# Shorter expert dispatch on VectorE in a four-layer attention and mixture-of-experts kernel

**Profile.** One profiled execution on the slowest core, in us unless ns is written; L12 is line 12 of the kernel. 1 busy time (PEld: TensorE's weight loads), 2 busy tenths in 40 slices (PEclk: granted clock), 3 DMA queues, 4 the chain that ended last, 5 costly groups with the idle time before them and its releaser, 6 DMA issues. The chain is left out here.

```text
span 2567.6 us, 52818 instructions
## 1 busy us (share of the span) xinstructions
PE 1885.7 (73%) x16257; PEld 1299.3 (51%) x16257; DVE 1682.2 (66%) x4786; ACT 1394.9 (54%) x3150; POOL 1398.4 (54%) x1485
## 2 busy tenths in 40 slices
PE   7999998986546561677767478777777629999993
PEld 4555556764434451445544334444444427777772
DVE  5888886865434442455555458888888637887773
ACT  5777764645333431444444067777777417777760
POOL 4555560102434345356556637878787736776665
PEclk9999998988766755788888578979888659999995
DMA  5000000002101001555544511111110036777757
GB/s 115 3 0 0 0 1 1 0 16 81 51 29 35 26 33 57 151 146 147 142 137 136 209 21 66 51 47 52 47 62 25 29 122 214 227 230 230 228 170 300
DMA packets 169830, 233.59 MB, mean 91 GB/s; under 512 B 60032, under 2 KB 131957, under 8 KB 162190
## 3 DMA queue, kind: packets, MB, share of 16 engines
q1 hardware_dynamic: 142446, 172.32, 22.4%
q0 software_dynamic: 26880, 52.27, 6.1%
q10 hardware_dynamic: 288, 6.42, 0.6%
HBM read 155.37 MB, written 79.23 MB: 91 GB/s over the span
## 5 line engine op out<-in xcount | busy, mean ns | idle before, releaser
L2688 POOL DMA_INDIRECT expert_out<-moe_yr,moe_to x448 | 475.4, 1061 | 341.7 <-DVE moe_yr L2667 223.9
L1565 POOL DMA_INDIRECT expert_rows<-d_row,d_pos x392 | 381.1, 972 | 355.7 <-issue 163.5
L2603 ACT ACTIVATE moe_ah<-moe_hps,moe_w 128x512 f32<-128x512 f32 (+1 forms) x336 | 229.9, 684 | 256.5 <-PE moe_hps L2553 181.0
L2644 DVE TENSOR_TENSOR moe_hl<-moe_ah,moe_hh 128x512 fp32r<-128x512 f32 (+1 forms) x336 | 232.9, 698 | 171.4 <-ACT moe_hh L2608 108.9
L1782 PE MATMUL scales_ptps<-ident,scales_pr 113*128 113x113 f32 x512 | 110.0, 319 | 124.1 <-DVE scales_sc L1880 81.7
L2551 PE MATMUL moe_hps<-moe_xh,moe_w 128*128 128x512 f32 (+1 forms) x336 | 142.4, 424 | 48.3 <-DMA moe_w<-moe_split 32.4
L550 POOL TENSOR_TENSOR window_pr<-window_pr,window_rc 113x392 f32<-113x392 f32 x128 | 109.1, 852 | 106.8 <-DVE window_rc L494 106.7
L1782 PEld LDWEIGHTS scales_ptps<-ident,scales_pr 113*128 113x128 f32 x512 | 67.9, 163 | 179.2 <-DVE scales_sc L1880 95.3
L2563 PE MATMUL moe_yps<-moe_hh,moe_w 128*128 128x512 f32 (+1 forms) x336 | 152.5, 454 | 2.7 <-issue 0.9
L2539 PE MATMUL moe_xps<-ident,moe_xb 128*128 128x128 f32 x448 | 79.3, 306 | 95.5 <-DMA moe_xb<-expert_rows 91.1
L2564 PE MATMUL moe_yps<-moe_hl,moe_w 128*128 128x512 f32 (+1 forms) x336 | 138.7, 413 | 0.0
(11 more groups left out here) (290 smaller groups left out, 5391.8 us busy)
## 6 DMA issues: line engine op xcount, KB each, us to landing
moe_w<-moe_split SPq DMA_DIRECT2D x56, 1026.5 KB
moe_xb<-expert_rows SPq DMA_DIRECT2D x112, 264.0 KB
moe_w<-moe_split SPq DMA_DIRECT2D x56, 449.5 KB
c_yy<-expert_out SPq DMA_DIRECT2D x28, 448.0 KB
final_yy<-expert_out SPq DMA_DIRECT2D x28, 448.0 KB
expert_out<-moe_yr,moe_to POOLq DMA_INDIRECT x448
X<-in_x SPq DMA_DIRECT2D x32, 196.0 KB
expert_rows<-d_row,d_pos POOLq DMA_INDIRECT x392
```

The costliest lines, as they stand in the source:

```text
L1565: pool.indirect_dma_start(out=self.rows_dram, out_offset=bass.IndirectOffsetOnAxis(ap=self.pos[j][:, i, k:k + 1], axis=0), in_=self.row[j] ...
L2603: act.activation(ah[n % NH][0:P, :], hps[n % 3][0:P, :], func, bias=bias(b, k)[0:P]).then_inc(h_done, 1)
L2644: dve.tensor_tensor(hl[n % NH][0:P, :], ah[n % NH][0:P, :], hh[n % NH][0:P, :].bitcast(F32), ALU.subtract).then_inc(hl_done, 1)
L2688: pool.indirect_dma_start(out=y_dram, out_offset=bass.IndirectOffsetOnAxis(ap=to[j][:, t:t + 1], axis=0), in_=yr[j][:, t, :], in_offset=No ...
```

**Starting point.**

| | us |
|---|---|
| median of three runs | 2551.14 |
| lowest, highest | 2543.06, 2556.58 |
| profiled execution, its time | 2569.39 |
| profiled execution, its span | 2567.6 |
| busy in the span: PE, DVE, ACT, POOL | 1885.7, 1682.2, 1394.9, 1398.4 |

**Computes.**

```python
x = _L0_conv_ref(x, ...)
x = _L1_conv_ref(x, ...)
t = _to_tokens(x)
t = t + _L2_attn_ref(_ln_t(t))
t = t + _L2_ffn_ref(_ln_t(t), Wg, bg, W1, b1, W2, b2)
t = t + _L3_attn_ref(_ln_t(t), Wq, bq, Wk, bk, Wv, bv)
t = t + _L3_ffn_ref(_ln_t(t), Wr, br, W1, b1, W2, b2)
```

```python
scores = jnp.einsum('bne,ex->bnx', x, Wg) + bg
topk_vals, topk_idx = jax.lax.top_k(scores, TOP_K)
gates = jax.nn.softmax(topk_vals, axis=-1)
```

**Patch.** Five things change in the dispatch, and one in the attention of d3.

1. `count` and `more` are gone: `seen` has one more row at its front that holds the running count, and one reduction over that row and the chunk's tiles writes the next chunk's front row (before: a reduction and an addition).
2. `idf` is gone: `pick` compares the integer indices, and ACT's `names` reads them. `idx` gets a second buffer for that.
3. `spot` is gone: the reduction in `place` writes the integers `pos` itself.
4. The difference of the gates is written by a new function `second` on ACT, as 1 - 2 * (first gate), behind `names`.
5. The order moves. In d3 `weigh`, now one reciprocal, comes behind `count_up` in pair 2 (before: pair 3, ahead of `place`), and ACT's `gate` goes ahead of the turned copy and of `inverses` in pair 2 (before: behind them). In d2 `weigh` comes right behind `place`, ahead of the next chunk's `choose` (before: behind `choose`, `count_up` and `norm`).
6. `top2` is a reduction over one strided operand (before: an elementwise maximum of two).

```diff
         with self.nc.allow_low_precision(reason="counts of at most 98 are exact"):
+            dve.tensor_reduce(self.seen[1 - h][:, 0, :], seen[:, 0:1 + nt, :].rearrange("p t e -> p e t"), AX_X, ALU.add).then_inc(self.count_done, 1)
...
-        dve.tensor_copy(idf[:, 0:nt, :], idx[:, 0:nt, 0:2]).then_inc(self.idf_done, 1)
...
-                          idf[:, 0:nt, :][:, :, :, None].to_broadcast(pairs), ALU.is_equal).then_inc(self.pick_done, 1)
+                          idx[:, 0:nt, 0:2][:, :, :, None].to_broadcast(pairs), ALU.is_equal).then_inc(self.pick_done, 1)
...
-        dve.tensor_reduce(self.more[:, :], seen[:, 0:nt, :].rearrange("p t e -> p e t"), AX_X, ALU.add).then_inc(self.more_done, 1)
...
-        dve.tensor_tensor(self.count[1 - h][:, :], self.count[h][:, :], self.more[:, :], ALU.add).then_inc(self.count_done, 1)
...
+    def second(self, act, c):
+
+        row = self.row[c % self.NR]
+        nt = self.chunks[c][1]
+        act.wait_ge(self.g0_done, c + 1)
+        act.activation(row[:, 0:nt, C + 3], row[:, 0:nt, C + 2], ACT.Identity, bias=self.ones_f[:, 0:1], scale=-2.0).then_inc(self.col_done, 1)
...
-        dve.scalar_tensor_tensor(out=row[:, 0:nt, C + 3], in0=self.ex[:, 0:nt], scalar=-1.0, in1=row[:, 0:nt, C + 2],
-                                 op0=ALU.add, op1=ALU.mult).then_inc(self.col_done, 1)
...
-        dve.tensor_reduce(self.spot[:, 0:nt, :], self.at[:, 0:nt, :, :], AX_X, ALU.add).then_inc(self.spot_done, 1)
...
-        dve.tensor_copy(self.pos[j][:, 0:nt, :], self.spot[:, 0:nt, :]).then_inc(self.pos_done, 1)
+        with self.nc.allow_low_precision(reason="one place and zeros, all whole numbers"):
+            dve.tensor_reduce(self.pos[j][:, 0:nt, :], self.at[:, 0:nt, :, :], AX_X, ALU.add).then_inc(self.pos_done, 1)
...
-                dve.tensor_tensor(top2[:, :], m[:, :, 0], m[:, :, 2], ALU.max).then_inc(top2_done, 1)
+                dve.tensor_reduce(top2[:, :], m[:, :, 0:CLASSES:2], AX_X, ALU.max).then_inc(top2_done, 1)
```

More of the change, by code:

```diff
@@ L1335, in positions @@
         pe.matmul(out, self.below[:, :], flat, start=True, stop=False, skip_group_check=True)
-        pe.matmul(out, self.ones[:, :], self.count[c % 2][:, :][:, None, :].to_broadcast([C, nt, EXPERTS]), start=False, stop=False,
+        pe.matmul(out, self.ones[:, :], self.seen[c % 2][:, 0:1, :].to_broadcast([C, nt, EXPERTS]), start=False, stop=False,
                   skip_group_check=True)
@@ L1346, in totals @@
         pe.wait_ge(self.at_done, n)
-        pe.matmul(self.small[:, 0:EXPERTS], self.ones[:, :], self.count[n % 2][:, :], start=True, stop=True).then_inc(self.total_mm, 1)
+        pe.matmul(self.small[:, 0:EXPERTS], self.ones[:, :], self.seen[n % 2][:, 0, :], start=True, stop=True).then_inc(self.total_mm, 1)
     def split_high(self, act, x):
@@ L1480, in count_up @@
             dve.wait_ge(self.pos_mm, c - 1)
-            dve.wait_ge(self.more_done, c - 1)
-        dve.tensor_tensor(seen[:, 0:nt, :], pick[:, 0:nt, 0, :], pick[:, 0:nt, 1, :], ALU.add).then_inc(self.seen_done, 1)
+        dve.tensor_tensor(seen[:, 1:1 + nt, :], pick[:, 0:nt, 0, :], pick[:, 0:nt, 1, :], ALU.add).then_inc(self.seen_done, 1)
         dve.wait_ge(self.seen_done, c + 1)
         dve.wait_ge(self.count_done, c + 1)
-        dve.tensor_reduce(self.more[:, :], seen[:, 0:nt, :].rearrange("p t e -> p e t"), AX_X, ALU.add).then_inc(self.more_done, 1)
-        dve.wait_ge(self.more_done, c + 1)
         if c >= 1:
             dve.wait_ge(self.pos_mm, c)
-        dve.tensor_tensor(self.count[1 - h][:, :], self.count[h][:, :], self.more[:, :], ALU.add).then_inc(self.count_done, 1)
+        with self.nc.allow_low_precision(reason="counts of at most 98 are exact"):
+            dve.tensor_reduce(self.seen[1 - h][:, 0, :], seen[:, 0:1 + nt, :].rearrange("p t e -> p e t"), AX_X, ALU.add).then_inc(self.count_done, 1)
     def weigh(self, dve, c):
@@ L1948, in body @@
                             d.count_up(dve, c)
+                            d.weigh(dve, c)
                     if p == 3:
@@ L2162, in body @@
                         d.rstd(act, c)
+                    if p == 2 and c is not None:
+                        d.gate(act, c)
                     turned(*pair(s, p, -9))
@@ L2175, in body @@
                         square(s.ahead(3))
-                        if c is not None:
-                            d.gate(act, c)
                         k_out(s.ahead(2), (0,))
@@ L2183, in body @@
                             d.names(act, c)
+                            d.second(act, c)
                         if due(s.g) and s.g % 3 == 0 and s.g // 3 <= EXPERTS:
@@ L2384, in _ @@
                     norm(s + 3)
-                for c in chunks(s - 2):
-                    d.weigh(dve, c)
                 for q in quads(s):
```

42 lines of the change are left out of this document (16 added, 26 removed).

**Outcome.** Faster: a run takes 1.6% less time than it did.

The changed kernel took 2511.05 us (median of 5 runs, 2493.75 to 2526.09) against 2551.14: a ratio of 0.9842, interval 0.981 to 0.9874, 40 us less. The forecast was 28 us less, 2523 us; the time lies in its range. The direction and the two places were right, both sizes were too small, and for d2 the gain came, but not for the reason given: the earlier start of the scatters that the prediction counted on isn't in the traces.

A forecast was written before the change was run, and what follows sets the result against it. It took VectorE as what d3's matmuls wait for, and d2 as engines stopping together, ended by GpSimd's scatters. 14 (d3) + 11 (d2) + 3 (end of d3) = 28 us off 2551: 2523 us, range 2475 to 2552.

The forecast's parts named there:

- the earlier start of the scatters: In d2, scatters wait for `second` behind `names` instead of DVE's gates' difference, so start 2.0 us earlier, 11 times.
- d3, VectorE: In d3, 2.2 us a step less VectorE work; bound 34 us from PE's pair-0 waits, half taken: 17 us.
- The maximum at zero: In d3's pair 1, `top2` as a reduction only moves its wait to the bias behind it; counted as zero.
- ScalarE's `second`: In d3, one more ACT instruction of 0.30 us between `names` and the scatter, in 7 of 23 steps: 3 us lost.
- `gate`: In d3, ACT's earlier gate delays the copy and inverses, 6 us; pair 3's earlier maximum gains 4; both set to zero.
- d2 (11 us): In d2, scatters starting 2.0 us earlier 11 times give 22 us at most; half taken, 11 us.
- two readings: In d2, either all that follows the scatters moves with them, 22 us, or their time is lost wherever it falls, nothing.
- End of d3: The last 5 chunks run without attention around them; four fewer VectorE instructions for each give 3 us.
- The wait is handed on: Rival, chance 0.22: DVE stands longer at the bias, POOL's chain sets d3's step; 2551 us, no change.
- All of it returns: Rival, chance 0.18: DVE last in every d3 step and earlier scatters end d2's stops earlier; 59 us, 2492 us.
- the no-change case: The outcome of POOL's chain setting d3's step, 2551 us, chance 0.22; it set the range's upper end, 2552.
- The slower case: Rival, chance 0.10: `gate` delays every `inverses` and `second` every scatter, in d2 too, nothing won; 2578 us.

The follow-up runs named there:

- experiment 6: Changed kernel with GpSimd's subtraction of the weights in d3 moved from pair 0 to the step's end: 2494.55 us, ratio 0.9791.
- experiments 2 and 3: Kernel before with only the strided maximum as a reduction: 2562.32 us, ratio 1.0003; changed kernel with that maximum back to two operands: 2502.95 us, 0.9845.
- experiment 4: Changed kernel with d3's scale and bias fused into one instruction a tile that reads the logits from PSUM: 2489.95 us, ratio 0.9765.
- experiment 8: Changed kernel with d3's `gate` on ScalarE back behind the square and the reciprocal back in pair 3: 2507.73 us, ratio 0.9818.
- Experiment 7: Changed kernel with d2's reciprocal put back behind the choice, the counts and the norm: 2511.71 us, ratio 0.9831.
- experiment 10: Changed kernel with every scatter of d2 issued a second time into a spare buffer: 2762.88 us in one run, d2 698.2 us.

**Why the prediction was right or wrong.**

**d3, VectorE (17 us, before ScalarE's 3).** Right in place, too small. The step lost 0.65 us in the two profiled executions, and 24 us in the means of the stage. In the prediction 34 us was the bound, and half was taken because GpSimd releases the step in many cases. The rows show which: counted from one subtraction of pair 0 to the next, the 16 steps without GpSimd's subtraction of the weights fell from 17.1 to 15.7 us on average, by 1.4 of the 2.2 that DVE lost, and the 8 with it rose from 18.5 to 19.1. So two steps in three gained nearly two thirds, and the third gained nothing; that GpSimd's wait for the copy and the subtraction hold it is borne out by experiment 6, where these long steps are gone. The term was mis-sized by the halving, which was a guess; a count of the steps by kind (18.5 and 17.1 us) stood in the trace of before and wasn't made.

**The maximum at zero.** Right, and shown from both sides (experiments 2 and 3). The sign that the prediction named, the bias at about 1 us, came as 1147 ns alone and, larger than named, 1625 with the rest. The Trainium skill, page "SBUF — State Buffer", section "Who interferes with whom", has the rule by which a reduction never contends with GpSimd and an instruction with two inputs in SBUF does; the rows of the maximum and of the bias agree, the fused instruction of experiment 4 too, which has one full operand in SBUF beside PSUM (220 ns).

**ScalarE's `second` (-3 us) and `gate` (0).** The gate at zero held (experiment 8), and GpSimd's wait for the inverses fell from 32.7 to 11.2 us instead of rising. GpSimd's wait for ScalarE's last row entry rose from 12.8 us to 21.3, more than the 3 us that were set down for it; what that costs in time was not measured by itself.

**d2 (11 us).** Too small by half, and for the wrong reason; this is the step that failed. The prediction had two readings: the stops move with the scatters, 22 us at most, or the engines merely lose the scatters' time wherever it falls, and then an earlier start gives nothing. It took the mean of both. The start 2.0 us earlier, which it gave to both, isn't there: `second` is the last to come, 0.86 us ahead of the scatter, and from the end of `place` the scatters start as late as before (3.67 against 3.77 us). Experiment 7 agrees: the order is worth nothing that shows. Of the readings experiment 10 bears out the second for what stands behind the first eight scatters of a run, since added scatters cost their whole time. What is worth something follows from the same reading, and the prediction drew the opposite: if little work lies beside the scatters, the work between their runs is a chain, and what is taken out of it counts. It had set 25 x 4 x 0.17 = 17 us of VectorE's work at zero, as lying beside waits. Over the whole stage DVE is busy 184.6 us in d2 of after where it was busy 200.8, 16 us less; the time between the runs of scatters fell from 155.2 to 137.8 us even with the old order, 17 us less; d2 fell by 22. That the four instructions are the cause is argued from these sums; no run put them back one by one, ScalarE's taking over of the gates' difference went with them, and the scatters fell into more runs of eight, beside which VectorE works on.

**End of d3 (3 us).** Not there in the two profiled executions: from the 28th chunk's bias to the last chunk's it takes 56.1 us in before and 56.4 in after.

**The sum.** 14 + 11 + 3 = 28 was forecast; about 24 + 22 + 0 = 46 by the stages, 40 and 45 by the timed runs. The range held because its lower end took in the full d3 bound and d2's 17 us. That d2 gained at all, as was forecast, is luck as far as the forecast's term goes, whose reason isn't in the traces.

**The rivals.** The wait is handed on, but it doesn't take the gain with it, because only pair 1 hands it on: the standing of the gates' difference, the places and the count (1144, 484 and 447 ns less 167, 203 and 206, 1.5 us a step) is gone for good, while that in pair 1 grew by 0.35 us (1625 against 1275). "All of it returns" (59 us) is nearer than the no-change case, though with 46 us not reached. The slower case, in which ScalarE holds up everything, didn't come; in d2 it is ScalarE's `second` that the scatters wait for.

**What to carry to other kernels.**

When two engines share a resource, an instruction that no longer waits for it is worth only what can go ahead of the next one that does: look at what follows it in its queue before its saved time is counted. Where engines stop together, first settle whether the stop moves with its cause or is lost wherever it falls (adding to the cause tells), since in the second case an earlier start is worth nothing and the work of the chain between the stops counts. And before an earlier start is counted, ask which wait ends last once the old one is gone. A step with two kinds of turns is forecast by kind, not by its mean.

**What the runs showed of the hardware.**

While GpSimd issues a long run of indirect scatters in d2, the other engines come to a stop one after the other: in before and after VectorE is busy for some 45% of the time of a run's first eight scatters and for 10 to 15% behind them, and it goes on mostly 2 to 4 us after the last of a run of 16 or 24 and 5 us after one of 32. A scatter that makes a run longer costs its 1.26 us of the kernel's time in full (196 more, 245 us of GpSimd's time: d2 259 to 266 us longer). After a run of eight VectorE mostly goes on at once, and in d3, where scatters come two at a time, it works on beside them (in after two of them start at 1640.45 and 1641.76 us, and VectorE starts instructions at 1641.80, 1641.90 and 1642.39). DVE's waits are put down to "remote" in these stops, and PE's matmuls stand in the trace long before DVE sees them done (32 us in the stop above); what holds them isn't settled by these runs, nor why short runs escape.

A VectorE instruction with one operand in PSUM, one in SBUF and a column of SBUF as its scalar doesn't stand behind GpSimd's products (220 ns, the mean of 75, and none over 228; a product runs beside 54 of them), so one way out of the wait is to fuse with the step that still reads PSUM.
